# Twelve inverse square roots of the middle layer computed on VectorE alone, in a three-layer attention and expert kernel

**Profile.** How to read it: one execution, slowest core, us unless ns; L and a number is a source line. 1 busy time by engine, 2 the same in 40 slices (tenths; PEclk the granted TensorE clock), 3 DMA queues, 4 the chain that set the end, 5 groups by cost and what they waited for, 6 DMA issues and landing times.

```text
span 1519.1 us, 27267 instructions
## 1 busy us (share of the span) xinstructions
PE 1436.0 (95%) x10368; PEld 541.1 (36%) x10368; DVE 756.3 (50%) x2014; ACT 1270.0 (84%) x1584; POOL 323.1 (21%) x471
## 2 busy tenths in 40 slices
PE   3899999999999999999999999999999999999999
PEld 3222222236666532212222222223222322365656
DVE  6565665445667622422432442346766654454543
ACT  2899999985555579999999999999999999856564
POOL 3334342100021303301401420114343421000000
PEclk8899999999999999999999999999999999999999
DMA  5442524100000211221230231132414232000000
GB/s 182 125 134 59 148 51 134 49 1 1 0 1 22 74 40 44 69 72 25 67 93 25 67 93 25 46 100 54 144 50 134 71 114 49 1 11 12 8 14 14
DMA packets 67774, 92.10 MB, mean 61 GB/s; under 512 B 6320, under 2 KB 43440, under 8 KB 67504
## 3 DMA queue, kind: packets, MB, share of 16 engines
q1 hardware_dynamic: 67140, 89.59, 20.4%
q10 hardware_dynamic: 492, 0.66, 0.2%
HBM read 48.55 MB, written 41.68 MB: 59 GB/s over the span
## 4 chain that ended last, share of the span: by engine, by line
PE 32%; ACT 19%; issue 13%; DVE 2%; ACTq 0%; POOL 0%; POOLq 0%; DVEq 0%
ACT probs L811 19%; PE PS L653 10%; PE PS L572 7%; PE PS L595 5%; PE PS L665 5%; PE PS L482 2%; PE PS L487 1%; PE PS L500 1%; PE PS L622 0%; PE PS L637 0%; PE PS L496 0%; DVE QS L1104 0%; DVE rest L1106 0%; ACT guess L778 0%; PE PS L477 0%
## 5 line engine op out<-in xcount | busy, mean ns | idle before, releaser
L811 ACT ACTIVATE probs<-PS 128x1024 f32<-128x1024 f32 (+2 forms) x1152 | 1019.8, 1077 | 37.7 <-PE PS L595 29.6
L572 PE MATMUL PS<-probs,V 128*9 128x512 f32 (+3 forms) x5120 | 588.0, 531 | 16.5 <-DVE oT L1161 6.2
L595 PE MATMUL PS<-EQ,EK 64*128 64x512 bf16 (+3 forms) x2560 | 391.6, 352 | 42.6 <-ACT probs L811 12.4
L595 PEld LDWEIGHTS PS<-EQ,EK 64*128 64x128 bf16 x2560 | 101.0, 93 | 540.3 <-ACT probs L811 486.0
L850 ACT ACTIVATE probs<-PS 128x512 f32<-128x512 f32 x208 | 122.0, 597 | 138.2 <-PE PS L653 137.8
L1161 DVE STREAM_TRANSPOSE oT<-PS 128x512 f32<-128x512 f32 x96 | 68.7, 716 | 269.3 <-PE PS L572 269.0
L653 PE MATMUL PS<-probs,w_ffn 128*128 128x512 f32 x320 | 145.6, 594 | 0.0
L572 PEld LDWEIGHTS PS<-probs,V 128*9 128x9 f32 x5120 | 76.8, 88 | 184.1 <-issue 139.5
L653 PE MATMUL PS<-QS,w_ffn 128*128 128x512 f32 x288 | 135.3, 596 | 0.0
L1646 POOL TENSOR_SCALAR_AFFINE_SELECT probs<-probs 128x512 f32<-128x512 f32 (+1 forms) x106 | 63.2, 600 | 301.6 <-ACT probs L811 301.6
L1577 POOL TENSOR_TENSOR turn_a<-nq 128x256 f32<-128x256 f32 x88 | 55.6, 661 | 327.2 <-DVE nq L1085 326.5
(11 more groups left out here) (153 smaller groups left out, 980.7 us busy)
## 6 DMA issues: line engine op xcount, KB each, us to landing
EQ<-q_rows SPq DMA_DIRECT2D x96, 224.0 KB
EK<-k_rows SPq DMA_DIRECT2D x94, 224.0 KB
q_rows<-QS SPq DMA_DIRECT2D x22, 384.0 KB, 2.9
k_rows<-QS SPq DMA_DIRECT2D x22, 384.0 KB, 3.0
q_rows<-QS SPq DMA_DIRECT2D x22, 256.0 KB, 2.3
k_rows<-QS SPq DMA_DIRECT2D x22, 256.0 KB, 2.3
q_rows<-QS SPq DMA_DIRECT2D x22, 128.0 KB, 1.8
k_rows<-QS SPq DMA_DIRECT2D x22, 128.0 KB, 1.8
```

The costliest lines, as they stand in the source:

```text
L572: ins = nc.tensor.matmul(O_sums[BLOCK * h:BLOCK * h + D + 1, off:GW], V[:, k % 2, i, HH * (r % HGS) + h, :], probs[:, slot, col:col + GW - ...
L595: ins = nc.tensor.matmul(PS[:, unit.bank + j, col:col + w], EK[rows_of, r % 2, pair, i * P:(i + 1) * P], EQ[rows_of, r % 2, pair, c * GW + ...
L811: nc.scalar.activation(probs[:, unit.slot:unit.slot + unit.banks, 0:unit.width], PS[:, unit.bank:unit.bank + unit.banks, 0:unit.width], AC ...
```

**Starting point.**

| what | before |
|---|---|
| median time of three runs | 1521.39 us |
| the profiled execution's own time | 1520.78 us |
| its span in the trace | 1519.1 us |
| TensorE busy over the span | 1436.0 us (95%) |
| ScalarE busy over the span | 1270.0 us (84%) |
| VectorE busy over the span | 756.3 us (50%) |
| GpSimd busy over the span | 323.1 us (21%) |
| mean granted TensorE clock | 0.992 of full speed |

**Computes.**

```python
def _layernorm(x, axis=-1, eps=1e-05):
    m = jnp.mean(x, axis=axis, keepdims=True)
    v = jnp.var(x, axis=axis, keepdims=True)
    return (x - m) / jnp.sqrt(v + eps)
...
        def rms(t):
            var = jnp.mean(t * t, axis=-1, keepdims=True) + EPS
            return g_rms * (t * jax.lax.rsqrt(var))
        q, k = (rms(q), rms(k))
...
        scores = jnp.einsum('bhtd,bhsd->bhts', qh, kh) * scale + 1.0
        attn = jax.nn.softmax(scores, axis=-1)
        y = jnp.einsum('bhts,bhsd->bhtd', attn, vh)
        y = y.transpose(0, 2, 1, 3).reshape(B, T, C)
        return y @ wproj.T
...
    x = x + 0.5 * _L0_ffn_ref(_layernorm(x, axis=-1), ...)
    x = x + _L0_attn_ref(_layernorm(x, axis=-1), ...)
    x = x + 0.5 * _L0_ffn_ref(_layernorm(x, axis=-1), ...)
```

**Change tried.** The roots that are due during the middle layer's cycles (eight of the kind "half", four of the kind "rows") are no longer made from ScalarE's guess. VectorE makes a seed by shifting and inverting the number's bits and one multiplication, and refines it by three steps of Newton's. ScalarE's two instructions for each of these roots are gone, and so are the semaphores between the two engines. The half roots of these cycles now stand at step 7 of their head group in VectorE's list and no longer at step 9. The roots of the other layers stay as they were.

```diff
+def without_logarithm(what):
+    kind, k = what[:2]
+    return kind != "x" and B <= k - (1 if kind == "half" else 2) < 2 * B
+
+SEED = 0.67709 * 2.0 ** -65
...
+        seed = sb("seed", [P, P])
...
                 causal = LAYERS[cycle // B][1]
                 k = cycle + 1
-                if k < CYCLES and k != B and r in (1, 2) and n == (2 if causal else 5):
+                if not causal:
+                    return None
+                if k < CYCLES and k != B and r in (1, 2) and n == 2:
                     return half_root(k, r - 1)
                 k = cycle + 2
                 if k < CYCLES and k not in (B, B + 1) and r == 3:
-                    if n == (4 if causal else 1):
+                    if n == 4:
                         return rows_root(k)
...
+            def alone_root(value, cols, to):
+
+                y, t = seed[:, 0:cols], better[:, 0:cols]
+                step(v.tensor_scalar(y.bitcast(I32), value.bitcast(I32), 1, 0x7FFFFFFF, ALU.logical_shift_right,
+                                     ALU.bitwise_xor))
+                settle()
+                step(v.tensor_scalar(y, y, SEED, None, ALU.mult))
+                for k in range(3):
+                    settle()
+                    step(v.tensor_tensor(t, y, y, ALU.mult))
+                    settle()
+                    step(v.scalar_tensor_tensor(t, t, -0.5, value, ALU.mult, ALU.mult))
+                    settle()
+                    if k < 2:
+                        step(v.scalar_tensor_tensor(y, t, 1.5, y, ALU.add, ALU.mult))
+                if len(to.shape) == 3:
+                    y, t = (a.rearrange("p (a t) -> p a t", t=TB) for a in (y, t))
+                step(v.scalar_tensor_tensor(to, t, 1.5, y, ALU.add, ALU.mult))
+                settle()
+
             def better_root(what, value, cols, to):
 
+                if without_logarithm(what):
+                    alone_root(value, cols, to)
+                    return
...
-                v.tensor_scalar(ve[:, 0, :], nv, 1.0 / C, LN_EPS, ALU.mult, ALU.add).then_inc(s["v_ready"], 1)
+                ins = v.tensor_scalar(ve[:, 0, :], nv, 1.0 / C, LN_EPS, ALU.mult, ALU.add)
+                if without_logarithm(("rows", k)):
+                    step(ins)
+                    settle()
+                else:
+                    ins.then_inc(s["v_ready"], 1)
...
-                        if projects and hg in (1, 2) and n == (5 if causal else 9):
+                        if projects and hg in (1, 2) and n == (5 if causal else 7):
                             root_half(cycle + 1, hg - 1)
```

More of the change, by code:

```diff
@@ L1036, in reduce_half @@
                     settle()
-                v.tensor_scalar(var8[:, :], red8[:, :], 1.0 / D, FFN_EPS if LAYERS[k // B][1] else ATT_EPS, ALU.mult,
-                                ALU.add).then_inc(s["v_ready"], 1)
+                ins = v.tensor_scalar(var8[:, :], red8[:, :], 1.0 / D, FFN_EPS if LAYERS[k // B][1] else ATT_EPS, ALU.mult,
+                                      ALU.add)
+                if without_logarithm(("half", k, a)):
+                    step(ins)
+                    settle()
+                else:
+                    ins.then_inc(s["v_ready"], 1)
             def root_half(k, a):
```

**Outcome.** Run time stayed within half a per cent, down by 0.24%.

The changed kernel takes 1518.22 us (median of 18 runs, 1517.31 to 1519.4); the kernel before, run beside it, 1521.81 us (18 runs, 1520.92 to 1523.27). The ratio is 0.9976, with a 95% interval of 0.9969 to 0.9982: 3.6 us less, 0.24%. The profiled execution took 1517.77 us, its span is 1516.0 us.

The account below looks back on a forecast made before the run. ScalarE was taken to pace the middle layer, TensorE close behind. Removing 24 instructions gains 4.0 us, less about 0.3 us for TensorE's small slack, VectorE's added work counted as nothing: 1517.7 us, between 1516.6 and 1519.8.

Parts of the forecast that it names:

- the distance between starts: ScalarE, middle layer: a removed instruction is worth what it pushes back the next start, about 0.19 or 0.11 us, not its duration.
- 4.0 us in all: ScalarE, middle layer: gain from 24 removed instructions, 16 x 0.195 + 8 x 0.11 = 4.0 us.
- 0.3 us off the 4.0: Middle layer: TensorE has some 4% of slack, so about 0.3 us of the gain may become ScalarE's waits for scores.
- 3.3 us for a half root: VectorE, before the transpose at step 9: a 3.3 us half root fits into 6.46 us of idle time, counted as nothing.
- the danger that the forecast named: VectorE's longer roots delay transposes that free the output bank: 6.4 us on top of the gain, about 1523.8 us; slower 0.05.
- 0.8 us twice per cycle: Transposes freeing the output bank come late, 0.8 us each, twice per cycle in four cycles, 6.4 us.

**Why the prediction was right, and where its room was misjudged.**

**The main cause.** ScalarE paces the middle layer, and the 24 logarithms and exponentials that left it, the 12 roots' first halves, had pushed every later exponential back. Taking them away shortened the layer by 3.73 us (465.37 to 461.64) and the kernel by 3.6 us (1521.81 to 1518.22 us). Putting 24 such instructions back at the same places, with a result that nobody uses, made the layer 465.37 us long again, with VectorE's new roots still in place.

**What an instruction was worth.** The forecast priced them by the distance between starts, not by their length in the records: 0.20 us for one of 128 columns that is drawn 0.38 to 0.40 us long, 0.11 us for one of 8 columns drawn 0.56 to 0.58 us long, 4.0 us in all. By length it would have been about 10.8 us (eight pairs of 0.78 us and four of about 1.15 us). The measured price is 0.375 us for a half root's pair (forecast 0.39) and 0.17 to 0.19 us for the pair of a rows root (forecast 0.22), together 8 x 0.375 + 4 x 0.18 = 3.7 us. The Trainium skill, page "ScalarE: Activation LUTs", section "What ACT_TABLE_LOAD costs", gives 186 ns + 0.833 ns per column for such an instruction with immediate scale and bias, and an overlap of about 93 ns between neighbours; as an estimate from that page, 0.20 us for 128 columns and 0.10 us for 8, and this case's starts agree, with 0.20 and 0.11 us. For 1024 columns the same estimate gives 0.946 us, where the trace shows a start every 0.904 us out of PSUM; the measurement decides.

**What TensorE kept.** The forecast took 0.3 us off the 4.0 because TensorE has little slack, and 0.27 us went missing. The cause was the one named; the size had been worked out from no row, so that it came so close is in part luck. The larger part is seen at the rows' logarithm. The kernel before has 1.02 us there between the starts of the two exponentials around it, the kernel after 1.04 us without it: ScalarE now waits 0.14 us for scores that TensorE delivers behind a transposition of q, so this one instruction had been nearly free. The rows root's other instruction gave back its 0.10 us, and six exponentials further on a wait for scores became 0.08 us shorter (from 1.07 to 0.99 us between starts). Where the half roots' instructions stood, the exponentials now start 0.90 us apart, so they gave back their full 0.20 us each, of which 0.025 us per cycle went into a longer wait at the next projection. That ScalarE sets the pace is thus true of most of the layer but not of all of it: 498 exponentials at 0.904 us make 450 us of the 461.64, so some 11 us are waits for TensorE, which ScalarE's busy time (139.03 us of 140 in the kernel before) does not show. That the step decides was shown directly: sixteen instructions of 128 columns put where ScalarE waits 0.3 to 0.4 us for TensorE's projections cost nothing (the layer took 461.59 us), where at the old places those of a half root cost 0.19 us each.

**VectorE's longer roots.** The forecast said that 3.3 us for a half root fit into the idle time ahead of the transpose and counted nothing. That is what came out, but the room was misjudged: it was read at the first half root of a cycle alone, with 6.46 us of idle time. At the second one the kernel before has only 5.28 us, since VectorE first drains and splits a tile there, and one step takes 1.16 us instead of 0.23 beside a GpSimd instruction. So the root takes 4.35 us there and only 0.50 us are left. With three more steps of Newton's (2.9 us more for a half root) that transpose came late, TensorE lost 2.1 us per cycle and the kernel took 1526.33 us. So the danger that the forecast named, late transposes that hold the PSUM bank of the output sums, is real, and the change stays clear of it by half a microsecond. The forecast's price for it, 0.8 us twice per cycle, stood on no row; with the longer roots it came once per cycle, 2.1 us each time.

**The move to step 7.** The forecast gave it no gain of its own, and alone, with ScalarE's logarithm kept, it left the layer at 465.37 us. What it does for the change is to take the root out from behind the transpose at step 9, where it stood before; whether the long roots would also be free there was not tried.

**The time.** 1517.7 us was forecast, between 1516.6 and 1519.8; 1518.22 us was measured. The kernel before took 1521.81 us in the runs beside it, 0.4 us more than in the three runs that the forecast started from; the difference, 3.6 us, is what was forecast (3.7).

**What to carry to other kernels.**

On an engine that paces a stretch, an instruction is worth what it pushes back the next start, not its length in the trace, and only in steps where the engine isn't waiting for another anyway; read both off the distances between starts. Work moved to a half idle engine is free up to the next thing that the pacing engines want from it: measure the room at every place where it will stand, not at one, since here it was 2.63 us at the one and 0.50 us at the other. A dummy instruction put back at the old place, and the same one put into a gap, tell in two runs whether an engine's time was the cause, and where that time counts.

**What the runs showed of the hardware.**

VectorE's multiplication of one tile by a number, 128x128 in SBUF, takes 0.23 us, but 1.16 us beside a GpSimd instruction. The timeline of GpSimd in the kernel after, at the second half root:

```profile
736.83 1.17 POOL L1667 TENSOR_TENSOR QS<-rest,QS 128x512 bf16<-128x512 f32 x1 [9.26 <-DVE QS L1119]
```

It ends at 738.00 us, and VectorE's multiplication, begun at 736.92, at 738.08 us, as if it waited for the other to be done. It is so at the second half root of all four cycles (1.16 us, ends 0.08 us apart), while at the first, with GpSimd idle, the step takes 0.23 us. The Trainium skill, page "SBUF — State Buffer", section "SBUF: two separate sides", describes the port pair that the two engines share as an exclusive lock: where a VectorE instruction needs that pair, whichever of the two starts first holds it for its whole instruction. This trace agrees, with those two ends 0.08 us apart.

The middle layer repeats to a hundredth of a microsecond from kernel to kernel (465.37 us three times), while whole runs of one kernel spread over 1.5 to 3.5 us. In the traces the difference arises ahead of the first transpose, which starts between 50.60 and 52.65 us in the six kernels. In that stretch the granted clock falls from 1.00 in the first 20 us to a mean of 0.60 between 20 and 50 us in the kernel before, a mixture of the levels 1.2 and 2.4 GHz. TensorE was busy for 6.33 of the first 20 us and for 15.20 of the next 30, the DMA engines for 0.79 and 0.52 of the time. Which of the two, clock or DMA, makes the spread, if either does, stays open. The windows view of the two stretches:

```profile
0.00:20.00 20.00, 6.33 (x24) 4.97 (x24) 10.35 (x51) 5.46 (x9) 5.97 (x13) 1.00 0.79 278
20.00:50.00 30.00, 15.20 (x86) 8.92 (x86) 18.89 (x62) 12.16 (x21) 12.28 (x20) 0.60 0.52 148
```
